# State-space loop: the folds leave GpSimd, and one product with C in eight moves there

### Which function is being tuned?

```python
def step(h, ins):
    d_t, B_t, C_t, u_t = ins
    dA = jnp.exp(d_t[:, :, None] * A)
    h = h * dA + (d_t * u_t)[:, :, None] * B_t[:, None, :]
    y = jnp.einsum('bds,bs->bd', h, C_t)
    return (h, y)
...
y = ys.transpose(1, 0, 2) + xm * D_ssm
y = y * jax.nn.silu(res)
```

### What was edited?

GpSimd makes no folds; TensorE takes two matmuls for each unit. For pair 3 of each body (`POOL_PAIRS`) VectorE scans into `pool_state` in SBUF, and GpSimd multiplies it by C in place, three pairs later in its order; TensorE adds its four rows after the sums of pair 5. `part` now holds the other seven pairs of a body (`OWN`). In the cross attention that follows, waits are restated in the new counts, the folds at the end of the loop are gone, and `v` is stored in a tighter layout (128 columns for a block instead of 160).

```diff
+    POOL_PAIRS, SUM_BEHIND, POOL_BEHIND = (3,), 2, 3
...
-    folded_part = sb("folded_part", [128, 2, N])
+    pool_state = sb("pool_state", [128, 2, CH, N])
...
+    own = lambda g, c: OWN * g + c - sum(1 for p in POOL_PAIRS if p < c)
+    shared = lambda g, c: SHARED * g + POOL_PAIRS.index(c)
+    part_of = lambda g, u: 2 * (own(g, u // 2) % (PARTS // 2)) + u % 2
+    sums = lambda g, u: 2 * own(g, u // 2) + u % 2 + 1
...
         def sum_states(g, slot, u):
...
-            if u in FOLDED:
-                pe.wait_ge(part_folded, folds(g, u))
-                last = nc.tensor.matmul(y_ps[:, h, 0:N], const["ident"][:], folded_part[:, (folds(g, u) - 1) % 2, :], start=False, stop=False)
-            else:
-                pe.wait_ge(weighted, n // 2 + 1)
-                for i in range(CH):
-                    last = nc.tensor.matmul(y_ps[:, h, 0:N], const["ident"][:], part[:, u % PARTS, i, :], start=False,
-                                            stop=u == UNITS - 1 and i == CH - 1)
-            last.then_inc(summed, 1)
+            pe.wait_ge(weighted, own(g, u // 2) + 1)
+            for i in range(CH):
+                last = nc.tensor.matmul(y_ps[:, h, 0:N], const["ident"][:], part[:, part_of(g, u), i, :], start=False,
+                                        stop=u == UNITS - 1 and i == CH - 1)
+            last.then_inc(summed, 1)
+
+        def sum_pool_states(g, c):
+
+            pe.wait_ge(pool_weighted, shared(g, c) + 1)
+            for h in range(2):
                 for i in range(CH):
+                    last = nc.tensor.matmul(y_ps[:, h, 0:N], const["ident"][:], pool_state[:, h, i, :], start=False, stop=False)
+            last.then_inc(pool_summed, 1)
...
+                if c - 1 - SUM_BEHIND in POOL_PAIRS:
+                    sum_pool_states(g, c - 1 - SUM_BEHIND)
...
         def scan(g, u):
...
-            after(dve, weighted, (n - SLOTS) // 2 + 1)
+            if u // 2 in POOL_PAIRS:
+                after(dve, pool_summed, shared(g, u // 2))
+                dst = pool_state[:, u % 2]
+            else:
+                after(dve, weighted, own(g, u // 2))
+                dst = state_ps[:, u % SLOTS]
...
         def body(g, slot):     # VectorE
...
-                weigh(g, c)
+                if c not in POOL_PAIRS:
+                    weigh(g, c)
...
-        def fold(g, u):
...
-            nc.gpsimd.tensor_tensor(folded_part[:, k % 2, :], part[:, u % PARTS, 0, :], part[:, u % PARTS, 1, :], ALU.add).then_inc(part_folded, 1)
...
+        def weigh(g, c):       # GpSimd
+
+            pool.wait_ge(scanned, UNITS * g + 2 * c + 2)
+            pool.wait_ge(c_in[g % 2][c // (PAIRS // BC_PARTS)], 16 * (g // 2) + 16)
+            rows = c_rows(g % 2)[:, CH * c:CH * c + CH].unsqueeze(1).to_broadcast([128, 2, CH, N])
+            nc.gpsimd.tensor_tensor(pool_state[:], pool_state[:], rows, ALU.mult).then_inc(pool_weighted, 1)
+
+        def push_and_weigh(g, slot, c):
 
             push(g, slot, c)
-            behind = UNITS * g + 2 * c - FOLD_BEHIND
-            if behind >= 0:
-                fold(behind // UNITS, behind % UNITS)
+            if c - POOL_BEHIND in POOL_PAIRS:
+                weigh(g, c - POOL_BEHIND)
```

More of the change, by code:

```diff
@@ L771, in cross_attention @@
     KEYS = G * KV
-    BODIES, PAIRS = 8, 8
+    BODIES, PAIRS, OWN, SHARED = 8, 8, 7, 1
     s = Scope(nc, stack, "xa", phases)
@@ L775, in cross_attention @@
     normed_x, weighted, scanned = (end.sems[n] for n in ("normed", "weighted", "scanned"))
-    gated, remembered, activated = (end.sems[n] for n in ("gated", "remembered", "activated"))
+    gated, remembered, activated, pool_weighted = (end.sems[n] for n in ("gated", "remembered", "activated", "pool_weighted"))
     def sb(name, shape, dtype=F32):
@@ L802, in cross_attention @@
     cT = sb("cT", [128, 2, G, KV])
-    v = sb("v", [KV, 2, G, 4, HG * (Q + HD)])
+    v = sb("v", [KV, 2, G, 4, HG * Q])
     scales, biases = sb("scales", [128, 2]), sb("biases", [128, 4, HG])
@@ L904, in score_pair @@
                 pe.wait_ge(scanned, 2 * PAIRS * BODIES)
-                pe.wait_ge(weighted, PAIRS * BODIES)
+                pe.wait_ge(weighted, OWN * BODIES)
             if n == UNITS:
@@ L991, in evict @@
                 if g == 0:
-                    act.wait_ge(weighted, PAIRS * (BODIES - 1))
+                    act.wait_ge(weighted, OWN * (BODIES - 1))
+                    act.wait_ge(pool_weighted, SHARED * (BODIES - 1))
                 ins = nc.scalar.copy(xT[:, g, :], side[:])
@@ L995, in evict @@
                 act.wait_ge(zeros_ok, 2 * g + 2)
-                ins = nc.scalar.copy(v[:, g].rearrange("p b j (h e) -> p b (j h) e", h=HG)[:, :, :, 0:HD],
-                                     side[0:KV, :].rearrange("p (b h e) -> p b h e", b=G, h=H))
+                whole = v[:, g]
+                blocks = bass.AP(tensor=whole.tensor, offset=whole.offset, ap=[whole.ap[0], [HG * Q, 4 * G], [Q + HD, HG], [1, HD]])
+                ins = nc.scalar.copy(blocks, side[0:KV, :].rearrange("p (n h e) -> p n h e", h=HG, e=HD))
             else:
@@ L1140, in make_ones @@
         def make_ones():
-            pool.wait_ge(weighted, PAIRS * (BODIES - 1))
+            pool.wait_ge(weighted, OWN * (BODIES - 1))
             nc.gpsimd.memset(ones[:], 0.0).then_inc(ones_ok, 1)
@@ L1176, in gpsimd @@
         tail = yield lead
[L1177 to L1182, removed]
+        for hg in range(1, HG):
+            add_parts(("q", 0, hg))
         tail(0)
@@ L2076, in states @@
     RING = 3
-    FOLDED, FOLD_BEHIND = tuple(range(0, UNITS, 2)), 6
+    POOL_PAIRS, SUM_BEHIND, POOL_BEHIND = (3,), 2, 3
+    SHARED = len(POOL_PAIRS)
+    OWN = PAIRS - SHARED
     BC_PARTS = 4
@@ L2144, in states @@
     taps_in = host.taps_in
-    part_folded = sem("part_folded")
+    pool_weighted, pool_summed = sem("pool_weighted"), sem("pool_summed")
     a_exp, a_ok, gam, zeroed, half_ok = (host.sems[n] for n in ("a_exp", "a_ok", "gam", "zeroed", "half_ok"))
@@ L2180, in source @@
         return (later["x1"] if v >= NG else x), G * (v % NG)
-    folds = lambda g, u: len(FOLDED) * g + sum(1 for f in FOLDED if f <= u)
+    own = lambda g, c: OWN * g + c - sum(1 for p in POOL_PAIRS if p < c)
+    shared = lambda g, c: SHARED * g + POOL_PAIRS.index(c)
+    part_of = lambda g, u: 2 * (own(g, u // 2) % (PARTS // 2)) + u % 2
+    sums = lambda g, u: 2 * own(g, u // 2) + u % 2 + 1
     def decay_at(n):
@@ L2210, in spread_rows @@
             after(sp, pushed, PAIRS * (g - 1))
-            after(sp, weighted, PAIRS * (g - 1))
+            after(sp, weighted, OWN * (g - 1))
+            after(sp, pool_weighted, SHARED * (g - 1))
             if g == 1:
@@ L2283, in sum_states @@
         def sum_states(g, slot, u):
-            n, h = UNITS * g + u, u % 2
+            h = u % 2
             if u == 0:
@@ L2353, in body @@
                     if c >= 1:
-                        sum_states(g, slot, u)
+                        if c - 1 not in POOL_PAIRS:
+                            sum_states(g, slot, u)
                     elif out >= 0:
@@ L2462, in silus @@
             nc.scalar.activation(gate[:, g % GATES], gate[:, g % GATES], ACT.Silu).then_inc(gates_ok, 1)
-            after(act, summed, UNITS * (g - 2) + 2 if g >= 2 else 0)
+            after(act, summed, sums(g - 2, 1) if g >= 2 else 0)
             after(act, drive_ok, g - 1)
@@ L2659, in scan @@
             dve.wait_ge(pushed, n // 2 + 1)
-            after(dve, weighted, (n - SLOTS) // 2 + 1)
+            if u // 2 in POOL_PAIRS:
[4 more added lines that the diff above has]
+                dst = state_ps[:, u % SLOTS]
             flat = lambda a: a.rearrange("p i t -> p (i t)")
-            nc.vector.tensor_tensor_scan(flat(state_ps[:, n % SLOTS]), flat(decay_at(n)), flat(push_all[:, n % PUSHES]), 0.0, ALU.mult, ALU.add).then_inc(scanned, 1)
+            nc.vector.tensor_tensor_scan(flat(dst), flat(decay_at(n)), flat(push_all[:, n % PUSHES]), 0.0, ALU.mult, ALU.add).then_inc(scanned, 1)
         def weigh(g, c):
@@ L2667, in weigh @@
             dve.wait_ge(scanned, n + 2)
-            if c % (PAIRS // BC_PARTS) == 0:
+            if c % (PAIRS // BC_PARTS) == 0 or c - 1 in POOL_PAIRS:
                 dve.wait_ge(c_in[g % 2][c // (PAIRS // BC_PARTS)], 16 * (g // 2) + 16)
-            after(dve, summed, n + 2 - PARTS)
-            first = n % PARTS
+            after(dve, summed, 2 * own(g, c) + 2 - PARTS)
+            first = part_of(g, 2 * c)
             rows = c_rows(g % 2)[:, CH * c:CH * c + CH].unsqueeze(1).to_broadcast([128, 2, CH, N])
@@ L2675, in gate_y @@
         def gate_y(g, slot):
-            dve.wait_ge(summed, UNITS * g + UNITS)
+            dve.wait_ge(summed, sums(g, UNITS - 1))
             dve.wait_ge(gates_ok, g + 1)
@@ L2816, in push @@
                                     ALU.mult).then_inc(pushed, 1)
-        def fold(g, u):
[L2820 to L2826, removed]
```

(16 more changed lines are left out.)

### Where does the old version spend its time?

How to read it: one execution, slowest core, us unless ns; L and a number is a source line. 1 busy time by engine, 2 the same in 40 slices (tenths; PEclk the granted TensorE clock), 3 DMA queues, 4 the chain that set the end, 5 groups by cost and what they waited for, 6 DMA issues and landing times. The chain is left out here.

```text
span 680.4 us, 12068 instructions; the slowest of 8 cores (676.6 to 680.4 us)
## 1 busy us (share of the span) xinstructions
PE 541.5 (80%) x4017; PEld 353.0 (52%) x4017; DVE 544.4 (80%) x977; ACT 408.8 (60%) x985; POOL 388.7 (57%) x354
## 2 busy tenths in 40 slices
PE   2799987669798858786968787868787899869894
PEld 1355655326365635454646464635465556535563
DVE  1666887896675689999999999999997548767886
ACT  1576834136454775867676768667674578346562
POOL 3547145533243288878787999876993243124442
PEclk9889996779899979899798888979898789979998
DMA  7830001000000355972818080707100000000000
GB/s 155 254 58 2 2 3 32 1 0 1 2 1 1 92 160 136 274 192 82 197 72 223 28 231 20 247 1 192 57 1 1 2 1 2 3 1 1 1 17 16
DMA packets 20240, 47.02 MB, mean 69 GB/s; under 512 B 6579, under 2 KB 9476, under 8 KB 19410
## 3 DMA queue, kind: packets, MB, share of 16 engines
q1 hardware_dynamic: 20178, 46.25, 25.1%
HBM read 45.46 MB, written 0.79 MB: 68 GB/s over the span
## 5 line engine op out<-in xcount | busy, mean ns | idle before, releaser
L2815 POOL TENSOR_TENSOR ss_push<-ss_b_all,ss_drive 128x1024 f32<-128x1024 f32 x64 | 150.6, 2354 | 9.6 <-DVE ss_drive L2194 9.0
L2662 DVE TENSOR_TENSOR_SCAN ss_state_ps<-ss_decay_ps,ss_push 128x512 f32<-128x512 f32 x128 | 149.9, 1217 | 5.4
L2512 ACT ACTIVATE ss_decay_ps<-ss_delta,ss_neg_a 128x254 f32<-128x254 f32 x256 | 109.5, 467 | 48.2 <-DVE ss_state_ps L2662 44.1
L2673 DVE TENSOR_TENSOR ss_part<-ss_state_ps,ss_c_all 128x1024 f32<-128x1024 f32 x64 | 78.4, 1225 | 6.8 <-PE ss_y_ps L2299 4.7
L2299 PE MATMUL ss_y_ps<-ss_part,w_first_ident 128*128 128x256 f32 x256 | 74.7, 420 | 0.0
L2295 PE MATMUL ss_y_ps<-ss_folded_part,w_first_ident 128*128 128x256 f32 x128 | 44.9, 435 | 36.8 <-POOL ss_folded_part L2827 36.8
L2827 POOL TENSOR_TENSOR ss_folded_part<-ss_part 128x256 f32<-128x256 f32 x64 | 46.8, 732 | 25.0 <-DVE ss_part L2673 24.8
L2299 PEld LDWEIGHTS ss_y_ps<-ss_part,w_first_ident 128*128 128x128 f32 x256 | 54.4, 214 | 11.3 <-issue 2.5
L2027 POOL TENSOR_TENSOR em_hid_low<-em_hid,em_hid_high 128x512 f16<-128x512 f32 x24 | 27.8, 1161 | 49.6 <-ACT em_hid_high L1779 49.4
L2027 POOL TENSOR_TENSOR gm_hid_low<-gm_hid,gm_hid_high 128x512 f16<-128x512 f32 x24 | 27.8, 1160 | 43.3 <-ACT gm_hid_high L1779 42.8
L2295 PEld LDWEIGHTS ss_y_ps<-ss_folded_part,w_first_ident 128*128 128x128 f32 x128 | 21.9, 202 | 51.4 <-POOL ss_folded_part L2827 47.7
(11 more groups left out here) (441 smaller groups left out, 1527.9 us busy)
## 6 DMA issues: line engine op xcount, KB each, us to landing
ss_b_all<-bc_dram SPq DMA_DIRECT2D x32, 512.0 KB, 10.5
ss_c_all<-bc_dram SPq DMA_DIRECT2D x32, 512.0 KB, 11.6
w_moe_d_gate<-d_gate SPq DMA_DIRECT2D x1, 1024.0 KB, 10.7
w_moe_d_up<-d_up SPq DMA_DIRECT2D x1, 1024.0 KB, 13.5
w_moe_d_down<-d_down SPq DMA_DIRECT2D x1, 1024.0 KB, 14.2
w_moe_e_gate<-e_gate SPq DMA_DIRECT2D x1, 1024.0 KB, 19.4
w_moe_e_up<-e_up SPq DMA_DIRECT2D x1, 1024.0 KB, 21.3
w_moe_e_down<-e_down SPq DMA_DIRECT2D x1, 1024.0 KB, 23.2
```

Of the source, the lines that this page charges most:

```text
L2512: last = nc.scalar.activation(seq(decay_at(n)[:, i, :]), seq(delta[:, slot, h, :]), ACT.Exp, scale=neg_a[:, h, CH * c + i:CH * c + i + 1])
L2662: nc.vector.tensor_tensor_scan(flat(state_ps[:, n % SLOTS]), flat(decay_at(n)), flat(push_all[:, n % PUSHES]), 0.0, ALU.mult, ALU.add).the ...
L2673: nc.vector.tensor_tensor(part[:, first:first + 2], state_ps[:], rows, ALU.mult).then_inc(weighted, 1)
L2815: nc.gpsimd.tensor_tensor(push_all[:, first:first + 2], rows, drive[:, slot].unsqueeze(2).to_broadcast([128, 2, CH, N]), ALU.mult).then_in ...
```

### What were the times without the change?

| | |
|---|---|
| time, median of 3 runs | 684.34 us (681.16 to 691.28) |
| profiled execution, its own time | 682.23 us |
| its span, slowest core | 680.4 us (cores 676.6 to 680.4) |
| TensorE busy | 541.5 us, 80% |
| VectorE busy | 544.4 us, 80% |
| ScalarE busy | 408.8 us, 60% |
| GpSimd busy | 388.7 us, 57% |
| granted TensorE clock, mean of the slowest core | 0.919 |

### Did it help?

New time over old: 1.0101, so slower.

The changed kernel takes 690.46 us (median of 20 runs, 685.29 to 733.86), the one before 682.63 us (20 runs). The ratio is 1.0101, 95% interval 1.007 to 1.0131: 1% slower, where 676 us was forecast. The ratio leaves out executions in which one die of the chip ran longer than the other at a lower clock, as in the one of 733.86 us. The profiled execution took 693.59 us. It shows two opposite movements.

A forecast was written before the change was run, and what follows sets the result against it. The prediction took VectorE to bound the state-space loop: 9.8 us saved less 2.5 us of added wait, about 7.3 us, and perhaps 1 us at the loop's end, gave 676 us, from 668 to 684.

The forecast's parts named there:

- VectorE sets the pace.: State-space loop: VectorE, busy 28.9 of 30 us, bounds it, ahead of GpSimd at 28.6 and TensorE at 26.3.
- 9.8 us leave the path: State-space loop: one product of 1.225 us leaves VectorE in each of eight bodies, shortening the path by 9.8 us.
- Scans into SBUF keep their time.: State-space loop: the 16 of 128 VectorE scans that now write SBUF instead of PSUM keep their 1.2 us.
- GpSimd gets lighter and has pushed far enough ahead.: State-space loop: GpSimd loses 46.8 us of folds, gains about 19 of products, and can wait for the fourth pair's scan.
- TensorE, 29.8 us heavier, makes the product wait 2.5 us more.: State-space loop: matmuls replacing folded halves add 29.8 us to TensorE; VectorE's product, waiting 2.6 us already, waits 2.5 more.
- The 3.7 us that TensorE had free in 30 us: State-space loop: TensorE's free time in a 30 us window, set against 3.7 us more work a body.
- Sum of 7.3 us in the loop, 1 us at its end.: Loop gain of 9.8 less 2.5, about 7.3 us, plus perhaps 1 us where no fold is left at its end.
- the stated way to the other side: State-space loop: TensorE, 30 us heavier, bounds most bodies, takes back 9.8 us and 5 to 10 more, giving 690 us.

### Why was the prediction wrong?

The measured outcome is 1.0% slower, 690.5 us against 682.6, and its main cause lies behind the loop. In the cross attention TensorE idles 1.47 us while it waits for a copy by ScalarE. In the changed kernel the granted clock falls from 1.00 (2.4 GHz) to 0.50 (1.2 GHz) within about 1 us after that, on all 8 cores of the profiled execution. It stays there for 38 us or more, and on the slowest core to the end of the attention 58 us later. The stage takes 20.8 us more on the slowest core: from the last gating of y, which ends the loop, to the attention's last reciprocal it is 91.1 us instead of 70.3. It is shown by a run: with six matmuls put into the idle time and nothing else changed, the kernel takes 669.0 us instead of 688.8 on the same chip, 2.05% under the kernel before (ratio 0.9795, 0.9762 to 0.9828). That is more than the loop gave. The filled kernel's attention, at 66.7 to 68.1 us, is also shorter than the 70.1 to 70.4 us of before, where a first fall of the clock in the same stage lasts 13 to 14 us and not 3 to 7.

- **"VectorE sets the pace."** Half right. It was busy 28.9 of 30 us, but GpSimd was at 28.6 and TensorE waited for its folds. With VectorE's fourth product cut to almost nothing and the folds left, the loop took 237.7 us on average of four cores, 1.7 us less than the average before, for 9 us of work that was gone. Two engines shared the bound.
- **"9.8 us leave the path" for the eight products.** Too much as a term of its own. With the folds gone, moving the product was worth 5.0 us (236.4 to 231.4 us from first to last gating), removing the folds 3.6 us (240.0 to 236.4). Part of the product's gain turned into waits of VectorE for ScalarE's copy of the out-projection, 6.3 us where none was in the list before; with the folds gone and all products on VectorE it was 0.5 us at most.
- **Scans into SBUF keep their time.** Right: 1.20 us against 1.22.
- **GpSimd gets lighter and has pushed far enough ahead.** Right: busy 362.8 us against 388.7, and its pushes now wait for VectorE.
- **TensorE, 29.8 us heavier, makes the product wait 2.5 us more.** Wrong in both. Summing the parts kept it busy 119.6 us before (74.7 and 44.9) and 133.0 us after (117.9, and 15.1 for GpSimd's pair), 13.4 us more: one of the 512 matmuls kept it busy for 0.26 us, where the forecast took the 0.29 us of the unfolded ones. And the product's wait fell from 2.6 to 0.4 us. TensorE no longer waited for folds (36.8 us before). That this outweighed the load fits the numbers and was not tested by itself. The 3.7 us that TensorE had free in 30 us were also read where the granted clock was 0.89; on a core with 1.00 in the same window it was busy 22.4 us, which leaves 7.6.
- **Sum of 7.3 us in the loop, 1 us at its end.** The sum held, in part by luck: the gain of the moved product was put 4.8 us too high, the folds' 3.6 us had no term of their own, and the 2.5 us of added wait never came. Measured are 8.3 us in the loop and 9.9 us at the last gating on the slowest core.
- **The failed step: the loop's gain was carried to the end unchanged.** The prediction took every later stage at its length before. The attention behind the loop grew by 20.8 us. The one edit to its work, the tighter `v`, put alone into the kernel before, left the stage at 70.0 to 72.9 us. Nor was this the stated way to the other side: TensorE did not become the bound of the bodies.

What was there to see: the kernel before already lost its clock in this stage, with 0.50 in the window from 540 to 550 us, for some 13 us in all. The Trainium skill, "TensorE: Matmul & The Clock Gate", Part 1, says that the throttled level, 1.2 GHz, is the default and that activity releases it to 2.4 GHz. The windows agree as to the levels (0.50 and 1.00), and not always as to the release: on the slowest core of the changed kernel TensorE was busy 55.0 of 55 us (545 to 600 us) and the granted clock stayed at 0.50.

What stays open is why the same 1.47 us are survived by all 8 profiled cores of the kernel before and by 1 of 8 in a second profile of the changed one. The runs show what it goes with: how long an earlier fall of the clock in the same stage had lasted. Where that was 3 to 4 us, as on 15 of the 16 profiled cores of the changed kernel, the clock fell again at the idle time; where it was 10 to 11 us, on three cores with only the tighter `v`, it fell for about 10 us; where it was 7 us, or 13 to 14 as before, it stayed up. The whole change, filled or not, gave 3 to 4 us on 29 of 32 profiled cores; with the product left on VectorE and only the folds gone it was 2 of 8, and with the folds kept none of 24. An early arrival is not what makes it short: on a chip where the changed kernel with the six matmuls ended its loop only at 519.2 to 524.3 us, no earlier than the 517.8 to 521.7 us of before, it was 3 to 4 us on all 8 cores. Why the earlier fall is short, and why that matters later, is not shown; that it is a matter of timing is a guess. The run that was to test it, with VectorE's fourth product cut down, hardly shortened the loop; its one core that ended the loop 4.7 us earlier than any of before kept its clock, so an early arrival alone does not always bring the fall. The tighter layout of `v` alone showed no low stretch over about 15 us, though three of its eight cores fell at the idle time for about 10 us.

### What carries over to other kernels?

A gain in one stage is worth its microseconds only if the next stages keep their clock: compare the granted clock of every later stage by windows on all cores before a difference is put down to the edited code. Where TensorE idles a microsecond or two just ahead of a long run of small matmuls, try filling that idle time with harmless matmuls: here it was worth 19.8 us. And take work off one engine together with the work that makes a second engine its equal: a product cut from VectorE alone gave 1.7 us, removing the folds 3.6, and removing the folds and moving the product together 8.3.

### What did the hardware show that was not expected?

- Two levels of one program: of 136 core spans of the changed kernel, 10 are 664 to 671 us with a granted clock of 0.921 or more, 126 are 678 us or more with 0.911 or less, and none lies between.
- What happens to the clock at one idle time goes with its course before: after an earlier fall of 3 to 4 us it fell on 15 of 15 cores of the changed kernel, after one of 13 to 14 us on none of 19 of the kernels with folds.
- At clock 0.50 the attention's TensorE is busy 45.0 of 45 us (545 to 590 us) with 427 matmuls; in the filled kernel it is busy 37.6 us of the same stretch with 585, the attention ending at 579 us.
- The six added matmuls took 1.47 us, as long as the idle time that they replaced, and delayed nothing: from the group ahead of them (542.61 us) to the next matmul (544.48 us) it is 1.87 us, as it was with idle time (542.43 to 544.30 us).
